# Two cross-attention layers with another order of the same steps on every engine

### What does this kernel compute?

```python
x = x + L0_xattn(layernorm(x), ctx, ctx, mask, ...)
x = x + L0_attn(layernorm(x), ...)
x = x + L0_ffn(layernorm(x), ...)
x = x + L1_xattn(layernorm(x), ctx, ctx, ...)
x = x + L1_attn(layernorm(x))
x = x + L1_ffn(layernorm(x), ...)

def xattn(q, k, v, mask, Wq, bq, Wk, bk, Wv, bv, Wo, bo):      # 16 heads of 16
    qh, kh, vh = split_heads(q @ Wq + bq), split_heads(k @ Wk + bk), split_heads(v @ Wv + bv)
    attn = einsum('bhqc,bhkc->bhqk', qh, kh) / 4
    attn = where(mask == 0, -inf, attn)                         # layer 0 alone
    attn = softmax(attn)
    return merge_heads(einsum('bhqk,bhkc->bhqc', attn, vh)) @ Wo + bo
```

### What does the change do?

Each engine's list for each layer is replaced by another order of the same steps. The steps, the tiles and the buffers stay as they are; a step may be done for another tile ahead of or behind its neighbours. The lists are cyclic, so the offsets matter only against each other. This is the whole diff.

```diff
--- before.py
+++ after.py
@@ -180,28 +180,27 @@
 CROSS_ORDERS = {
     True: {
         "tensor": (
-            "T30.0 Q.2 T31.0 A1.0 A2.0 A3.0 Z.0 K0.2 S1.1 O.0 T00.1 K1.2 T01.1 T10.1 W0.2 A0.1 T11.1 W1.2 "
-            "T20.1 S0.2 x.3 T21.1").split(),
+            "K1.2 T01.1 T10.1 O.0 S0.2 T11.1 W0.2 A0.1 T20.1 T21.1 W1.2 T30.1 T31.1 A2.1 x.3 S1.2 Q.3 "
+            "A1.1 T00.2 K0.3 Z.1 A3.1").split(),
         "scalar": (
-            "K1.1 c01.0 E10.0 E11.0 c11.0 E12.0 E13.0 c21.0 c31.0 Q.2 E00.1 E01.1 E02.1 K0.2 E03.1").split(),
+            "E00.3 c21.2 E01.3 E02.3 E03.3 Q.4 c31.2 E10.3 E11.3 K0.4 E12.3 K1.4 c01.3 E13.3 c11.3").split(),
         "vector": (
-            "M02.2 M03.2 stats.0 mul.1 M10.2 R.1 c00.2 M11.2 M12.2 M13.2 W0.3 xn.4 c10.2 W1.3 c20.2 x.4 "
-            "M00.3 c30.2 M01.3").split(),
+            "M12.4 c00.4 xn.6 mul.3 M13.4 c10.4 stats.2 R.3 M00.5 M01.5 W0.5 M02.5 c20.4 M03.5 W1.5 c30.4 "
+            "x.6 M10.5 M11.5").split(),
         "pool": (
-            "spread.4 bo.4").split(),
+            "spread.0 bo.-2").split(),
     },
     False: {
         "tensor": (
-            "T31.0 Q.2 A2.0 A1.0 Z.0 A3.0 K0.2 S1.1 O.0 T01.1 T00.1 K1.2 T11.1 T10.1 W0.2 A0.1 T20.1 W1.2 "
-            "T21.1 S0.2 x.3 T30.1").split(),
+            "K1.1 T11.0 A0.0 W0.1 A1.0 T20.0 W1.1 T21.0 S0.1 x.2 T30.0 T31.0 Q.2 A2.0 A3.0 Z.0 K0.2 T00.1 "
+            "S1.1 O.0 T10.1 T01.1").split(),
         "scalar": (
-            "E00.-1 Q.0 E01.-1 E02.-1 E03.-1 K0.0 E10.-1 c01.-1 K1.0 E11.-1 c11.-1 E12.-1 E13.-1 c21.-1 "
-            "c31.-1").split(),
+            "E12.-1 E13.-1 c21.-1 c31.-1 E00.0 Q.1 E01.0 E02.0 E03.0 K0.1 E10.0 c01.0 K1.1 c11.0 E11.0").split(),
         "vector": (
-            "M02.1 M03.1 mul.0 stats.-1 M10.1 R.0 M11.1 M12.1 c00.1 M13.1 c10.1 W0.2 c20.1 xn.3 W1.2 x.3 "
-            "M00.2 c30.1 M01.2").split(),
+            "M00.-1 M01.-1 M02.-1 M03.-1 mul.-2 c00.-1 xn.1 M10.-1 R.-2 c10.-1 M11.-1 M12.-1 M13.-1 W0.0 "
+            "c20.-1 stats.-2 W1.0 x.1 c30.-1").split(),
         "pool": (
-            "bo.3 spread.4").split(),
+            "bo.-5 spread.-5").split(),
     },
 }
```

### What does the profiler show before the change?

The page is one execution under the profiler, slowest core; times in us unless marked ns, Lnnn a source line. Parts: engine busy times, 40 slices in busy tenths (PEclk is TensorE's granted clock), DMA queues, the critical chain, the costliest instruction groups (busy, mean ns, idle before and its releaser), DMA issues. The chain is left out here.

```text
span 2034.5 us, 44343 instructions
## 1 busy us (share of the span) xinstructions
PE 1754.1 (86%) x16840; PEld 1236.3 (61%) x16841; DVE 1068.0 (52%) x2766; ACT 589.3 (29%) x1378; POOL 258.0 (13%) x328
## 2 busy tenths in 40 slices
PE   4999997699995499999999979999976249999990
PEld 2777765599984455555555537777755227677660
DVE  3666666466754356666666646666656302222223
ACT  2555554244431200000000025555543011111110
POOL 1101010255550000000000011101100320000005
PEclk9999999699998599999999989999987569999995
DMA  3101110500000000000000011101426110100104
GB/s 103 33 24 31 33 45 3 165 3 3 4 3 7 24 5 0 0 0 0 0 0 0 0 32 33 34 22 33 188 72 201 39 57 31 36 31 31 36 26 126
DMA packets 56368, 77.06 MB, mean 38 GB/s; under 512 B 6672, under 2 KB 40848, under 8 KB 56208
## 3 DMA queue, kind: packets, MB, share of 16 engines
q1 hardware_dynamic: 53136, 66.39, 10.4%
q0 software_dynamic: 3072, 8.39, 1.3%
HBM read 57.99 MB, written 16.78 MB: 37 GB/s over the span
## 5 line engine op out<-in xcount | busy, mean ns | idle before, releaser
L1240 PE MATMUL switch_m_ps<-switch_held_wqkv,switch_xnT 128*128 128x384 f32 x1024 | 358.7, 488 | 1.0 <-ACT switch_xnT L1280 1.0
L1240 PEld LDWEIGHTS switch_m_ps<-switch_held_wqkv,switch_xnT 128*128 128x128 f32 x1024 | 189.6, 191 | 140.0 <-issue 45.0
L1319 DVE SCALAR_TENSOR_TENSOR switch_qkv<-switch_m_ps,held_route,switch_qkv 128x384 f32<-128x384 f32 x240 | 148.2, 617 | 115.4 <-PE switch_m_ps L1240 114.8
L1786 PE MATMUL moe_h_ps<-moe_held_w,moe_xsT 128*128 x320 | 149.2, 610 | 0.8 <-ACT moe_xsT L1822 0.6
L373 PE MATMUL x_turn_ps<-res_ident,x_probs 128*128 128x128 f32 x1024 | 142.8, 275 | 4.5 <-DVE x_probsT L511 2.4
L1804 PE MATMUL moe_y_ps<-moe_held_w,moe_hiddenT 128*128 x640 | 144.8, 379 | 1.0 <-DVE moe_hiddenT L1840 1.0
L1845 DVE COPY moe_y<-moe_y_ps 128x256 f32<-128x256 f32 x40 | 17.0, 425 | 243.7 <-PE moe_y_ps L1804 243.7
L1804 PEld LDWEIGHTS moe_y_ps<-moe_held_w,moe_hiddenT 128*128 128x128 f32 x640 | 121.5, 190 | 34.4 <-issue 19.9
L1345 DVE SCALAR_TENSOR_TENSOR res_x<-switch_o_ps,held_route,res_x 128x256 f32 (+1 forms) x256 | 123.8, 484 | 34.8 <-PE switch_o_ps L1267 19.7
L373 PEld LDWEIGHTS x_turn_ps<-res_ident,x_probs 128*128 128x128 f32 x1024 | 118.0, 141 | 32.4 <-issue 19.8
L345 PE MATMUL x_stage_ps<-x_ctxT,x_weights_wk 128*128 128x512 f32 x256 | 130.8, 635 | 7.7 <-ACT x_queries L421 3.0
(11 more groups left out here) (275 smaller groups left out, 2644.7 us busy)
## 6 DMA issues: line engine op xcount, KB each, us to landing
x_ctxT<-in_ctx_T SPq DMA_DIRECT2D x32, 512.0 KB, 3.7
moe_held_w<-in_L_ffn_w SPq DMA_DIRECT2D x2, 8192.0 KB, 26.3
rows<-gate_zeros SPq DMA_DIRECT2D x1, 5120.0 KB, 16.6
moe_xs<-rows SPq DMA_DIRECT2D x40, 128.0 KB, 2.0
outs<-moe_y SPq DMA_DIRECT2D x40, 128.0 KB, 1.7
res_x<-in_x SPq DMA_DIRECT2D x2, 1024.0 KB, 6.7
switch_held_wo<-in_L_ffn_o_proj SPq DMA_DIRECT2D x1, 2048.0 KB, 17.9
out<-res_x SPq DMA_DIRECT2D x4, 512.0 KB, 3.4
```

The source lines that it names most:

```text
L1240: mm = nc.tensor.matmul(m_ps[e % M_BANKS][:, 0:3 * FFN_HEAD], xnT[p][:, k, :], wqkv[:, e, k, :], start=k == 0, stop=k == KC - 1)
L1319: ins = nc.vector.scalar_tensor_tensor(qkv[p][:, :], product, weight, qkv[p][:, :], ALU.mult, ALU.add)
L1786: mm = nc.tensor.matmul(h_ps[n][:, :], xsT[:, k, :], res.w1[:, bass.ds(e * KC + k, 1), n * 512:(n + 1) * 512].rearrange("p a f -> p (a f)" ...
```

### How long did it take before?

| | |
|---|---|
| time, median of 3 runs | 2036.88 us (2034.97 to 2037.85) |
| the profiled execution | 2036.28 us, span 2034.5 us |
| TensorE busy (matmul) | 1754.1 us, 86% |
| TensorE busy (weight load) | 1236.3 us, 61% |
| VectorE busy | 1068.0 us, 52% |
| ScalarE busy | 589.3 us, 29% |
| GpSimd busy | 258.0 us, 13% |
| mean granted TensorE clock | 0.925 |

### What did the forecast say?

TensorE was taken to bound both cross-attentions. About +0.1 us a tile in the first layer and +0.15 in the second, times 16, gave about +4 us; the forecast was 2039.5 us, range 2031 to 2047.

### Did it help?

New time over old: 1.0044, so close to no change.

| | before | after |
|---|---|---|
| median of 8 runs | 2036.84 us (2034.2 to 2039.03) | 2045.07 us (2042.28 to 2049.42) |
| ratio to before | | 1.0044, 95% interval 1.0032 to 1.0056 |
| span of the profiled execution | 2034.5 us | 2040.9 us |
| first key projection of the first layer to its last output projection | 327.02 us | 334.13 us |
| first turn of the tokens to last output projection, second layer | 324.13 us | 326.62 us |

The change costs 8.2 us. The trace puts 7.1 us more in the first layer and 2.5 in the second. That these two make 9.6, and the profiled spans only 6.4, lies in what comes behind: from the second layer's last output projection to the end the profile of before took 524.64 us and the one of after 520.94.

What follows compares the result with a forecast made beforehand.

Steps and rivals of the forecast that it cites:

- no change: Whole kernel: time stays the same, given a chance of 0.38, against 0.36 for slower and 0.26 for faster.
- no new wait: Both cross-attentions: reciprocal and multiplication for the output projection still fit, by durations, under a key projection and two turns.
- the price of visits: TensorE, both layers: each visit costs 0.25 to 0.35 us; first layer six a tile instead of four, second five instead of four.
- the wait that goes: First layer: a key projection's 0.38 us weight-load wait for the residual addition should go, about 0.3 us a tile, 5 us over 16.
- the drain: Fill and drain shift either way by 3 us; more work beside the first layer's last softmax, perhaps 1 us.

### Why was the prediction right in its range and missed the main term?

The change cost 8.2 us (2036.84 to 2045.07, ratio 1.0044 with an interval of 1.0032 to 1.0056), against a forecast of 2.6 more, whose own terms added up to 4. The time lay in the range, but that is luck: the largest term was not in the sum, and no change was held a little likelier than slower. Without that term, in the run with a second buffer told below, the kernel did not come out 4 us slower but at a ratio of 0.9992 (0.9982 to 1.0002).

**Main cause.** In the first layer's new order, TensorE waits for the division that the output projection needs: the projection starts 1.67 us after the turns ahead of it, and 0.94 us with a second buffer for the turned probabilities. That is 0.73 of the 0.84 us by which a tile's period grew (19.60 to 20.44). The chain is: VectorE's copy of the next tile's first turn cannot begin until the last value sum of the tile before has read the single buffer (it stands 4.2 us for that); the copy and the normalisation, 0.69 and 0.41 us busy, stand ahead of the reciprocal in VectorE's new list; so the reciprocal (1.75 us) begins 1.69 us after the start of that last sum, and 0.70 us after it with the second buffer. With the second buffer, and the new lists unchanged, the kernel took 2033.11 us. Each kernel is compared with the kernel before that ran beside it, so the ratios tell more than the times: from 1.0044 to 0.9992 the wait was worth 10.6 us, more than the whole loss.

**The step that failed** is the sentence that no new wait was to be found, because by their durations the reciprocal and multiplication fit under a key projection and two turns. Their durations do fit: with the second buffer they did, without any wait. What was wrong is where they start. The prediction summed durations alone and did not ask when the two steps ahead of them in VectorE's list could run. The turn that the copy reads is finished 4 us before the copy begins; what holds the copy is its second condition, that its target buffer be free. It is one line of the kernel (the copy waits for all sums of the tile before), and the old order never met it: there the turn itself came behind those sums, and over 200 us of the first layer the list of VectorE's waits names none ahead of the copy.

**Reordering one engine's list alone did not help.** With the division put ahead of the copy on VectorE the kernel took 2046.67 us and the period stayed at 20.44: a turn now waited 0.68 us for the copy. With the scores put ahead of the projection on TensorE it took 2058.2 us, since they wait for a maximum that stands behind the same division. Both have the same number of visits and buffers as the new order. The VectorE work that becomes possible when the last sum ends is too much for the time until TensorE needs it, and of the three trials only the second buffer, which takes the copy out of it, ended the wait. Moving the normalisation alone was not tried; the reciprocal follows it by 0.32 us and the copy by 0.92 in the trace, so by an estimate from these distances the wait would shrink and not end. The Trainium skill, in "Perfetto Trace Analysis", section Optimization Strategy, says that a gap that repeats on the engine that should be saturated can mean too little SBUF or PSUM for the next tile's buffers; the trace agrees, with 0.63 us of idle time ahead of each of ten output projections in 200 us, and none with the second buffer.

**Right in kind: the price of visits.** A visit is a stretch of matmuls on 32 columns or 32 rows between full-size ones, and was put at 0.25 to 0.35 us, the less when it follows a turn. One visit added behind a turn in the second layer's old order, and nothing else, made its period 0.33 us longer (19.17 to 19.50) and the kernel 2039.55 us, ratio 1.0023; so the lower price for one behind a turn did not hold there. The second layer's new order has one visit more; forecast +0.15 us a tile, measured +0.16 (19.17 to 19.33), 2.5 us for the layer. By the distances between the starts of its steps, sums take 0.14 us a tile more and turns 0.12 more, and the key projection that now runs into a turn instead of the scores takes 0.09 less. In the first layer, where the forecast was +0.1 us a tile, the period without the new wait was 19.74 against 19.60 (against the mean of 19.69 only 0.05 more, as three of the 13 periods before were 0.3 to 0.5 us longer). The Trainium skill, in "TensorEngine Tiling (Array Packing)", section Key Properties, says that a change of the tiling mode drains TensorE; the trace agrees that entering has a price: the value projection that runs into such a visit takes 1.92 us and the one that runs into a turn 1.72.

**Right: the wait that goes.** The old wait of the key projection for the residual addition is gone; the projection that now follows on the staging bank loads its weights without idle time. It was put at 0.3 us a tile; the key projection started 0.75 us after the turn ahead of it, and the projection now in its place starts 0.49 us after its turn, so it was worth about 0.25.

**Mis-sized: the drain.** The prediction allowed the ends 3 us either way and expected about 1 us more at the first layer's end. That end became 3.7 us shorter and the start 1.0 longer. With the second buffer the end became 4.7 us shorter than in the old order, and the layer takes 324.02 us, 3.0 less, which makes up for the second layer's 2.5. These are single profiles, and the old first-layer lists took 327.02 us in one and 328.43 in another. So the new first-layer order gains only with the buffer that it needs, a gain that the kernel's time does not show clear of noise, and the new second-layer order costs 2.5 us in each of the profiles that have it.

### What carries over to other kernels?

When steps are reordered on an in-order engine, check for each step all the conditions it waits for, also those that free its target: a step that was never held back may be so in its new place, and everything behind it in the list is held back with it. Where two pieces of work become possible at one moment and the next engine needs both soon, look whether a buffer ties them together: here swapping them only moved the wait, and a second buffer ended it. Count the changes between kinds of matmul too: on a fully busy TensorE one more visit to narrow strips cost 0.33 us a tile without any wait in the trace.

### What did the runs show of the hardware?

VectorE's normalisation xn, 0.41 us busy in the kernels before and after, took 0.94 us with the second buffer in each of the 13 tiles from the fourth on, where it came to run beside GpSimd's addition of the output bias:

```profile
157.66 0.94 DVE L100 TENSOR_SCALAR x_xn<-res_x,res_mean_var,res_rstd 128x256 f32<-128x256 f32 x1
...
157.72 0.73 POOL L457 TENSOR_TENSOR res_x<-res_x,x_weights_bo 128x256 f32<-128x256 f32 x1
```

GpSimd's 0.73 us is what it also took elsewhere, and xn ended 0.15 us after it. The second layer's first xn showed the same in the kernel before, beside a GpSimd memset that had begun earlier: it took 1.32 us and ended 0.15 us after the memset.

```profile
1181.87 3.58 POOL L469 MEMSET x_values<- 128x2048 f32 x2 [562.31 <-POOLq L45]
...
1184.27 1.32 DVE L100 TENSOR_SCALAR x_xn<-res_x,res_mean_var,res_rstd 128x256 f32<-128x256 f32 x1
```

VectorE's copy out of PSUM, which ran beside GpSimd's spreading of the queries, kept its 0.69 us. The Trainium skill, in "SBUF — State Buffer", section SBUF: two separate sides, says that VectorE, in some modes, and GpSimd share a pair of ports that the one that starts first holds for a whole instruction. The memset agrees. At 157.66 xn began 0.06 us before the addition, but GpSimd's spreading, which runs to 157.76, was still under way, so GpSimd may not have let go in between. No run was made to test it. It cost nothing here, as VectorE had 2.51 us to spare behind it.
